# Graph attention on eight cores: the last block summed tile by tile, its norm in three groups

## What was changed

In the last block the last two steps are no longer summed one after the other over all tiles: TensorE takes tile 0 through both steps, then tile 1, and so on, with the same 48 matmuls. The last norm goes in three groups (tiles 0 and 1, tile 2, tile 3), each with its own aggregate on VectorE and its own epsilon and power on GpSimd. ScalarE normalises tiles 0 and 1; VectorE tiles 2 and 3, as (r1 - mean) * rstd with no shift made. Tiles 2 and 3 get a store each. `G_DVE_REST`, empty before, goes away.

```diff
@@ -440,14 +443,14 @@
 
                 for n in range(0, NB - 1):
                     store(n)
-                sp.wait_ge(ln_done[2], 1)
+                sp.wait_ge(last_pair, 1)
                 sp.dma_start(out_v[NB - 1, :, half(0)], x1t[:, half(0), :]).then_inc(stored, 16)
-                for done in last_two:
+                for t, done in zip((2, 3), last_two):
                     sp.wait_ge(done, 1)
-                sp.dma_start(out_v[NB - 1, :, half(1)], x1t[:, half(1), :]).then_inc(stored, 16)
+                    sp.dma_start(out_v[NB - 1, :, t], x1t[:, t, :]).then_inc(stored, 16)
 
             batch()
-            sp.wait_ge(stored, (NB + 1) * 16 + AHEAD)
+            sp.wait_ge(stored, (NB + 2) * 16 + AHEAD)
 
         @block.gpsimd
         def _(pool):
@@ -652,14 +655,16 @@
 
             for k in range(NB * CH):
                 n, j = divmod(k, CH)
-                if j not in G_DVE_REST:
-                    g_rest(pool, k, g_rest_pool)
+                g_rest(pool, k, g_rest_pool)
                 if n == NB - 1 and j in LATE_RSTD:
                     rstd_late(LATE_RSTD.index(j))
                 for g, t in LATE_POOL.get(j, ()) if n == NB - 1 else ():
                     normalise_late(g, t)
-            for h in range(2):
-                rstd_half(2, 0, h)
+            for g, tiles in enumerate(LAST):
+                pool.wait_ge(last_mean, g + 1)
+                pool.tensor_scalar(rs[:, 0, tiles], mv[:, tiles, 1], EPS, None, ALU.add).then_inc(last_eps, 1)
+                pool.wait_ge(last_eps, g + 1)
+                pool.tensor_tensor(rs[:, 1, tiles], rs[:, 0, tiles], mhalf[:, tiles], ALU.pow).then_inc(last_rstd, 1)
 
         @block.scalar
         def _(act):
@@ -876,9 +881,10 @@
                 read_s1row(n)
             for n in range(NB):
                 gat(n)
-            normalise(2, 0, 0, x1t)
-            act.wait_ge(ln_shift[2], 2)
-            act.activation(x1t[:, 2, :], r1[:, 2, :], ACT.Identity, scale=rs[:, 1, 2:3], bias=nmr[:, 2:3]).then_inc(last_two[0], 1)
+            act.wait_ge(last_shift, 1)
+            for t in range(2):
+                last = act.activation(x1t[:, t, :], r1[:, t, :], ACT.Identity, scale=rs[:, 1, t:t + 1], bias=nmr[:, t:t + 1])
+            last.then_inc(last_pair, 1)
 
         @block.vector
         def _(dve):
@@ -1181,27 +1187,32 @@
             def finish_last():
 
                 n = NB - 1
-                for t in range(NT + 1):
-                    if t < NT:
-                        dve.wait_ge(acc_done, n * NT + t + 1 + AHEAD)
-                        dve.reciprocal(lrz[:, t:t + 1], g_acc(t)[:, 0:1]).then_inc(lrz_made, 1)
-                    if t > 0:
-                        dve.wait_ge(acc_read, n * NT + t + AHEAD)
-                        stats(2, t - 1)
+                for t in range(NT):
+                    dve.wait_ge(acc_done, n * NT + t + 1 + AHEAD)
+                    dve.reciprocal(lrz[:, t:t + 1], g_acc(t)[:, 0:1]).then_inc(lrz_made, 1)
+                    dve.wait_ge(lrz_made, n * NT + t + 1)
+                    dve.scalar_tensor_tensor(r1[:, t, :], g_acc(t)[:, 1:F + 1], lrz[:, t:t + 1], x1s[:, n, t, :],
+                                             ALU.mult, ALU.add).then_inc(acc_read, 1)
+                    dve.wait_ge(acc_read, n * NT + t + 1 + AHEAD)
+                    if t == 0:
+                        dve.wait_ge(late_mean, NB - 1)
+                    dve.bn_stats(st[:, t, :], r1[:, t, :]).then_inc(last_stats, 1)
+                    if t == 0:
+                        continue
+                    g = t - 1
+                    dve.wait_ge(last_stats, t + 1)
+                    for i in range(NT)[LAST[g]]:
+                        last = dve.bn_aggr(mv[:, i, :], st[:, i, :])
+                    last.then_inc(last_mean, 1)
                     if t == 2:
-                        mean_half(2, 0, 0)
-                    if t < NT:
-                        dve.wait_ge(lrz_made, n * NT + t + 1)
-                        dve.scalar_tensor_tensor(r1[:, t, :], g_acc(t)[:, 1:F + 1], lrz[:, t:t + 1], x1s[:, n, t, :],
-                                                 ALU.mult, ALU.add).then_inc(acc_read, 1)
-                mean_half(2, 0, 1)
-                for h in range(2):
-                    shifts_half(2, 0, h)
-
-            def normalise_last():
-
-                dve.wait_ge(ln_shift[2], 2)
-                dve.tensor_scalar(x1t[:, 3, :], r1[:, 3, :], rs[:, 1, 3:4], nmr[:, 3:4], ALU.mult, ALU.add).then_inc(last_two[1], 1)
+                        dve.wait_ge(last_rstd, 1)
+                        for i in range(2):
+                            last = dve.tensor_scalar(nmr[:, i:i + 1], mv[:, i, 0:1], rs[:, 1, i:i + 1], -1.0, ALU.mult, ALU.mult)
+                        last.then_inc(last_shift, 1)
+                for t, done in zip((2, 3), last_two):
+                    dve.wait_ge(last_rstd, t)
+                    dve.tensor_scalar(x1t[:, t, :], r1[:, t, :], mv[:, t, 0:1], rs[:, 1, t:t + 1],
+                                      ALU.subtract, ALU.mult).then_inc(done, 1)
 
             def stats_late(g):
@@ -1556,31 +1566,43 @@
                 pe.matmul(logit(u), lhsT=onesb, rhs=mdiag[:, n % 2, :, :].rearrange("p t c -> p (t c)"),
                           start=False, stop=True, skip_group_check=True).then_inc(g_shift, 1)
 
+            def gat_part(k, q):
+
+                n, j = divmod(k, CH)
+                acc = Sf[:, q, :]
+                cols = slice(q * P, (q + 1) * P)
+                for i in range(KT):
+                    m = j * KT + i
+                    first, end = j == 0 and i == 0, j == CH - 1 and i == KT - 1
+                    hi, lo = g_hi(k)[:, i, cols], prest[:, k % GR, i, cols]
+                    pe.matmul(acc[:, 0:F + 1], lhsT=hi, rhs=Vg[:, m, 0, 0:F + 1], start=first, stop=False)
+                    pe.matmul(acc[:, 1:F + 1], lhsT=hi, rhs=Vg[:, m, 1, 1:F + 1], start=False, stop=False)
+                    last = pe.matmul(acc[:, 0:F + 1], lhsT=lo, rhs=Vg[:, m, 0, 0:F + 1], start=False, stop=end)
+                return last
+
             def gat_sum(k, h):
 
                 n, j = divmod(k, CH)
-                if h == 0 and j in G_DVE_REST:
-                    pe.wait_ge(g_rest_dve, n * len(G_DVE_REST) + G_DVE_REST.index(j) + 1)
-                elif h == 0:
-                    pe.wait_ge(g_rest_pool, k + 1 - sum(x % CH in G_DVE_REST for x in range(k)))
+                if h == 0:
+                    pe.wait_ge(g_rest_pool, k + 1)
                 if k == 0 and h == 0:
                     pe.wait_ge(h_rest, MT)
                 for q in range(NT)[half(h)]:
                     if j == 0 and n > 0:
                         pe.wait_ge(acc_read, (n - 1) * NT + q + 1 + AHEAD)
-                    acc = Sf[:, q, :]
-                    cols = slice(q * P, (q + 1) * P)
-                    for i in range(KT):
-                        m = j * KT + i
-                        first, end = j == 0 and i == 0, j == CH - 1 and i == KT - 1
-                        hi, lo = g_hi(k)[:, i, cols], prest[:, k % GR, i, cols]
-                        pe.matmul(acc[:, 0:F + 1], lhsT=hi, rhs=Vg[:, m, 0, 0:F + 1], start=first, stop=False)
-                        pe.matmul(acc[:, 1:F + 1], lhsT=hi, rhs=Vg[:, m, 1, 1:F + 1], start=False, stop=False)
-                        last = pe.matmul(acc[:, 0:F + 1], lhsT=lo, rhs=Vg[:, m, 0, 0:F + 1], start=False, stop=end)
+                    last = gat_part(k, q)
                     if j == CH - 1:
                         last.then_inc(acc_done, 1)
                 if j < CH - 1 and h == 1:
                     last.then_inc(g_used, 1)
+
+            def gat_last():
+
+                for q in range(NT):
+                    for k in (NB * CH - 2, NB * CH - 1):
+                        pe.wait_ge(g_rest_pool, k + 1)
+                        last = gat_part(k, q)
+                    last.then_inc(acc_done, 1)
 
             def run_transpose(n):
@@ -1724,6 +1746,10 @@
                 if v == 0:
                     pe.wait_ge(s1row_made, NB)
                 gat_sum(*divmod(v, 2))
+            while shifted < UNITS:
+                shift(shifted)
+                shifted += 1
+            gat_last()
 
 
 NCORES = 8
```

More of the change, by code:

```diff
@@ L65, in adj_resnorm_kernel @@
     GLAG = 2
-    G_DVE_REST = ()
     G_LIFT = 10.0 * float(np.log(2.0))
@@ L227, in adj_resnorm_kernel @@
         g_leaky, g_shift, g_added, g_exped = sem("g_leaky"), sem("g_shift"), sem("g_added"), sem("g_exped")
-        g_rest_dve, g_rest_pool = sem("g_rest_dve"), sem("g_rest_pool")
+        g_rest_pool = sem("g_rest_pool")
         g_used, acc_done, lrz_made, acc_read = sem("g_used"), sem("acc_done"), sem("lrz_made"), sem("acc_read")
         stored, last_two = sem("stored"), [sem(f"last_tile{t}") for t in (2, 3)]
+        last_stats, last_mean, last_eps, last_rstd = sem("last_stats"), sem("last_mean"), sem("last_eps"), sem("last_rstd")
```

(5 more changed lines are left out.)

## What the kernel has to compute

```python
h = jnp.einsum('bnf,fo->bno', x, W)
e = leaky_relu(s1[:, :, None] + s2[:, None, :], negative_slope=0.2)
e = e + (1.0 - mask) * -1000000000.0
attention = softmax(e, axis=-1)
out = jnp.einsum('bnm,bmo->bno', attention, h)
...
x = _layernorm(x + out, axis=-1)   # (x - mean) / sqrt(var + 1e-5) over 256 features
```

## The kernel as it stood

| quantity | value |
|---|---|
| time, median of 3 runs | 475.82 us (475.73 to 476.48) |
| the profiled execution's own time | 475.98 us |
| its span on the slowest core | 474.2 us (all cores 472.0 to 474.2) |
| mean granted TensorE clock, all cores | 0.990 to 0.994 of full speed |
| busy share TensorE / VectorE / GpSimd / ScalarE | 92% / 84% / 73% / 66% |
| the last matmul of the kernel starts | 466.90, 0.27 us long |
| starts of the four reciprocals | 465.22, 465.89, 466.68, 467.79 |
| aggregate of two tiles on VectorE | 0.25 us, the last at 469.22 |
| two shifts of one column each, on VectorE | 0.30 us |
| adding epsilon on GpSimd | 0.24 us |
| issues of the two stores | 470.83 and 471.63, median 2.2 us to landing |
| store traffic | about 340 GB/s from 471.75 to 473.5 |

### Profiler output for the unedited kernel

One profiled execution on the slowest core, in us unless ns is written; L12 is line 12 of the kernel. 1 busy time (PEld: TensorE's weight loads), 2 busy tenths in 40 slices (PEclk: granted clock), 3 DMA queues, 4 the chain that ended last, 5 costly groups with the idle time before them and its releaser, 6 DMA issues.

```text
span 474.2 us, 12537 instructions; the slowest of 8 cores (472.0 to 474.2 us)
## 1 busy us (share of the span) xinstructions
PE 436.3 (92%) x5323; PEld 321.6 (68%) x5339; DVE 400.1 (84%) x692; ACT 314.8 (66%) x391; POOL 348.4 (73%) x291
## 2 busy tenths in 40 slices
PE   6998999999999989999988999988977989999994
PEld 3564767777776766786766776757843877787883
DVE  2455889999998989899999899999988899998734
ACT  2336768886755958766949655655677687868671
POOL 1333778899798799889899788987764565656791
PEclk9899999999999999999999999999998999999999
DMA  7898500743001020401310101001010000000022
GB/s 159 182 148 141 84 2 1 118 63 47 1 3 46 1 46 3 100 14 46 46 26 1 46 3 46 1 1 47 1 46 2 1 0 1 2 1 0 1 87 92
DMA packets 17255, 19.67 MB, mean 41 GB/s; under 512 B 1328, under 2 KB 15664, under 8 KB 17200
## 3 DMA queue, kind: packets, MB, share of 16 engines
q0 software_dynamic: 7488, 8.39, 12.4%
q1 hardware_dynamic: 9168, 9.97, 7.3%
q10 hardware_dynamic: 544, 0.52, 0.4%
HBM read 23.07 MB, written 2.10 MB: 53 GB/s over the span
## 4 chain that ended last, share of the span: by engine, by line
PE 56%; DVE 22%; POOL 8%; ACT 7%; issue 5%; POOLq 0%; DVEq 0%; ACTq 0%
PE R L1451 9%; PE S L1420 9%; DVE probs L951 9%; PE S L1372 5%; POOL prest L538 5%; PE S L1577 5%; PE S L1578 5%; PE S L1579 5%; PE R L1372 5%; PE R L1447 3%; ACT probs L704 3%; PE R L1448 2%; PE R L1449 2%; PE R L1556 2%; DVE st L990 2%
## 5 line engine op out<-in xcount | busy, mean ns | idle before, releaser
L538 POOL TENSOR_TENSOR prest<-probs 128x1024 f16<-128x1024 f32 x96 | 182.8, 1918 | 40.2 <-ACT probs L704 39.9
L704 ACT ACTIVATE probs<-probs,lift 128x1024 f32<-128x1024 f32 x128 | 145.5, 1148 | 80.1 <-DVE probs L951 79.7
L951 DVE SCALAR_TENSOR_TENSOR probs<-S,limit 128x1024 f32<-128x1024 f32 x128 | 151.3, 1215 | 2.1 <-PE S L1420 1.8
L1420 PE MATMUL S<-Q,K 64*128 64x512 f16 x768 | 96.3, 378 | 10.1 <-DVE probs L951 8.8
L1447 PE MATMUL R<-V,probs 128*128 128x65 f16 x768 | 100.7, 194 | 3.7 <-DVE osb L978 1.6
L1447 PEld LDWEIGHTS R<-V,probs 128*128 128x128 bf16 x768 | 83.6, 113 | 29.6 <-issue 18.5
L1448 PE MATMUL R<-V,probs 128*128 128x64 f16 x768 | 100.6, 194 | 0.0
L1449 PE MATMUL R<-V,prest 128*128 128x65 f16 x768 | 99.4, 192 | 0.0
L1451 PE MATMUL R<-V,probs 128*128 128x65 f32 x512 | 89.7, 288 | 0.0
L1451 PEld LDWEIGHTS R<-V,probs 128*128 128x128 f32 x512 | 76.7, 190 | 0.0
L1449 PEld LDWEIGHTS R<-V,prest 128*128 128x128 f16 x768 | 72.4, 99 | 0.0
(11 more groups left out here) (202 smaller groups left out, 798.0 us busy)
## 6 DMA issues: line engine op xcount, KB each, us to landing
limit<-adj POOLq DMA_DIRECT2D x12, 512.0 KB, 11.1
xin<-x SPq DMA_DIRECT2D x4, 512.0 KB, 4.0
Q<-x1t SPq DMA_DIRECT2D x4, 512.0 KB, 2.9
probs<-x SPq DMA_DIRECT2D x2, 512.0 KB, 11.0
Q<-adj POOLq DMA_DIRECT2D x4, 256.0 KB, 4.6
out<-xTh SPq DMA_DIRECT2D x2, 512.0 KB, 3.1
xin<-x SPq DMA_DIRECT2D x2, 256.0 KB, 4.5
x1t<-x SPq DMA_DIRECT2D x1, 512.0 KB, 9.8
```

What stands on the lines that cost most here:

```text
L538: pool.tensor_tensor(prest[:, t % SLOTS, :, :], probs[:, t % SLOTS, :, :], pbf[:, t % SLOTS, :, :], ALU.subtract).then_inc(pool_rest_made, 1)
L704: act.activation(probs[:, t % SLOTS, :, :], probs[:, t % SLOTS, :, :], ACT.Exp, scale=1.0 / SC, bias=lift[:, 0:1]).then_inc(exped, 1)
L951: dve.scalar_tensor_tensor(probs[:, t % SLOTS, :, :], S[:, t % 2, :, :], -CLIP, limit[:, tile(t), blk(n)].unsqueeze(1).to_broadcast([P, 2, ...
L1420: last = pe.matmul(S[:, t % 2, e, :], lhsT=K[rows_e, kk, o, m * P:(m + 1) * P], rhs=Q[rows_e, n, qk * FT + o, :], start=(kk, qk) == passes ...
```

## Timing with the edit

The edit hardly moved the run time (-0.33%).

The change makes the kernel faster: 474.82 us against 476.45 us (medians of six runs each), ratio 0.9967 with a 95% interval of 0.9956 to 0.9978, which is 1.6 us less. The kernel before had a median of 475.82 us in its first three runs and 476.45 us over all six.

A forecast was written before the change was run, and what follows sets the result against it. TensorE bounds until its last matmul, then a chain through VectorE, GpSimd, normalising and last store. 1.2 us ahead of the last store's issue plus its stretch cut from 2.6 to 2.1 us: 1.7 us off, 474.1 us, range 473.5 to 474.9.

The forecast's parts named there:

- VectorE gets its first tile late: Last block before the change: VectorE gets its first tile at 465.22 after idling 7.94 us; later tiles come every 0.66 us.
- strongest way to slower: Last 48 matmuls: TensorE waits for GpSimd's last remainder; if ready at 465.2, TensorE ends at 470.0, time 476.9 us.
- the aggregate end 1.9 us after the last matmul's start: Last tile on VectorE: start 467.5, reciprocal 0.17, read 0.48, statistics 0.43, aggregate 0.13 and gaps give 468.8.
- the power 3.05 us: Last tile on GpSimd: epsilon 0.24 and power 0.72 with gaps end at 469.95.
- the normalising 3.5 us: Last tile normalised on VectorE in 0.41 us, ending at 470.4.
- 0.6 us was forecast: Last tile: VectorE starts at 467.5, after the first pair's two shifts of 0.30 us.
- 1.2 us were forecast: Ahead of the last store's issue: normalising ends at 470.4, the old last store was issued at 471.63; 1.2 us go.
- the time from the last store's issue to the end: End of kernel: estimated to shorten from 2.6 to about 2.1 us.
- the stores stood behind each other before: Last stores before the change: both halves issued within 0.8 us, 512 KB taking 1.8 us of full traffic.
- only 128 KB come last: Last stores after the change: 256 KB go at about 468.7, 128 KB at 469.3, only 128 KB last.
- 1.7 us off: End of kernel, whole gain: 1.2 us before the last store's issue plus its stretch shortened from 2.6 to about 2.1 us.

## Looking back

### Why the prediction was right in the sum and wrong in one step

**What bounded the end.** The prediction said that TensorE works without a gap up to its last matmul, that VectorE gets its first tile late and then ends about 2 us behind it, and that a chain over GpSimd, the normalising and the last store follows. That is what the trace after shows from the other side: with each tile complete in turn, every 1.33 us, VectorE keeps up, and its last statistics end 1.63 us after the last matmul's start where it was 2.29 us. The prediction's strongest way to slower was that TensorE, which now needs GpSimd's last remainder (the float16 part of the exponentials) after 6 matmuls and not after 24, stands until it comes. That did not happen: the remainder was ready 0.55 to 0.59 us ahead on each of the eight cores, and the last 48 matmuls took 5.20 us from first to last start, as before.

**The main cause of the measured gain.** From the start of the last matmul to the end of the span the kernel took 7.39 us before and 5.50 us after, means over the eight cores. Of these 1.89 us, 0.71 lie ahead of the last aggregate on VectorE, which no longer falls behind TensorE (2.56 to 1.85 us); 0.66 lie between that aggregate and the last normalised tile, as the last group has one tile, no shift and no pass over ScalarE (2.13 to 1.47 us); and 0.52 lie in the last store, which carries 128 KB and not 256 KB (2.69 to 2.17 us). It takes both halves of the change. The new order alone, with the old norm and stores, brought the tail to 6.69 us (ratio 0.9981, 0.9961 to 1.0001). Everything but the order brought it to 7.20 us and the time nowhere (ratio 0.9999). The two halves alone give 0.70 + 0.19 = 0.89 us, together they give 1.89 us. The missing 1.00 us is in the main VectorE's backlog: the new loop, which takes the read, the statistics and the aggregate of one tile in a row, ends its last aggregate 3.56 us after the last matmul's start if the tiles arrive every 0.66 us (before: 2.56 us), and 1.85 us after it if they arrive every 1.33 us. The way from the aggregate to the end is the same with the new norm and stores in either order: 3.64 us, against 4.82 us before.

**The terms.** For the last tile the prediction had the aggregate end 1.9 us after the last matmul's start, the power 3.05 us and the normalising 3.5 us; measured were 1.84, 2.87 and 3.31 us on the slowest core. The power was taken at the 0.72 us of two columns, and for one column it is 0.57 us. The last tile's reciprocal started 0.49 us after the last matmul's start, where 0.6 us was forecast; 0.18 us of that is the first pair's two shifts, which stand ahead of it, since with the order alone and no shift there it was 0.31 us. No run tried the shifts at a later place. So 1.4 us went ahead of the last store's issue, where 1.2 us were forecast.

**The last store: right size, and of two reasons one failed.** The prediction gave the time from the last store's issue to the end 2.1 us in place of 2.6 us, and it was 2.1 us on the slowest core. It gave two reasons: that the stores stood behind each other before, and that only 128 KB come last. The first failed. It read 1.8 us of full traffic for both stores; the slices show about 1.6 us, and the two issues lay 0.80 us apart, about what 256 KB take at 340 GB/s. With tiles 2 and 3 in one store of 256 KB, and the store ahead of it issued 1.67 us earlier in place of 0.80 us, the stretch from the last normalised tile to the end was 2.66 us, nearly as long as the 2.69 us before; at most 0.1 us of it can be the store ahead. What shortens it is that the last store carries 128 KB and not 256 KB: 0.48 us. The Trainium skill, page "DMA: Bandwidth & Descriptors", section "Anatomy of one DMA — SWDGE (gpsimd) path", gives a transfer that GpSimd issues a fixed part of about 2.0 us and a part of bytes over 436 GB/s. These stores are issued by SyncE. For them too most of the stretch does not scale with the bytes (2.17 us with 128 KB, 2.66 us with 256 KB); the 128 KB more cost 0.48 us here, where that formula would give 0.30 us as an estimate.

**What each part of the norm is worth.** Put back one at a time in the whole change: the shift and ScalarE for tiles 2 and 3 lengthened the tail by 0.34 us (5.84 us), the norm in two groups by 0.68 us (6.17 us), one store for both tiles by 0.48 us (5.98 us). These are prices of going back from the whole change, one at a time, and need not add up to the gain: the last two both lengthen the stretch of the last store.

**The number.** Forecast were 1.7 us off and 474.1 us; the ratio makes it 1.6 us, the traces 1.89 us, and the time is 474.82 us, inside the range of 473.5 to 474.9 us. It lies near the upper edge because the kernel before, timed again beside it, stood at 476.45 and not at 475.82 us; the size of the gain was not what was off. That it still fell inside, by 0.08 us, is in part luck.

### What to carry to other kernels

At the end of a kernel, look at how fast finished pieces leave the bounding engine, and at how long the next engine needs for one. If the last loop nest finishes all pieces in its last pass, turn the last passes round so that pieces finish one by one, at the pace of their consumer; no work is added. The last pass's operands are then needed earlier, so see first that they are ready (here they were, by 0.55 us and more). Then cut what follows the last piece down to one piece: its own statistics, its own power, its own small store. The second step without the first can be worth next to nothing (0.19 us of 1.89 here), because a consumer that handles pieces strictly one after the other falls behind a burst.

### What the runs showed of the hardware

- The time from the last matmul to the end repeats to a few hundredths of a microsecond on all cores up to the last store's issue (the last normalised tile ends 3.31 to 3.33 us after the last matmul's start), while the start of the last matmul itself differs by up to 3.1 us between cores of one execution. A gain of 1 us at the end is read better from such a stretch than from spans.
- GpSimd's power takes 0.57 us for one column and 0.72 us for two. A one-column TENSOR_SCALAR on VectorE takes 0.18 to 0.21 us, one of 256 columns only 0.41 us. The Trainium skill, page "VectorE: DVE Perf Modes", section "The TRN2 errata — SBUF-src ops pay a fixed extra latency per instruction", says that such operations pay a fixed latency per instruction, and these rows agree.
- Issuing a store of 256 KB occupies SyncE's queue for 0.37 us and one of 128 KB for 0.34 us, or 0.43 us right behind another issue; two small ones close together took 0.82 us, and the tail was 0.18 us longer with them.
